# A graph layer's edge loop: sums for two quads of edges at once, turned by transposes; five gather buffers; 16-bit target rows; the loop's beginning in another order

## The chip, the cores and the metric

One Trainium2 (trn2) chip; the kernel runs on one of its cores. The time is that of one execution on the device in microseconds (us). Before the change three runs gave 1251.51, 1255.97 and 1258.99 us (median 1255.97). A changed kernel counts as faster or slower by its median against that.

## The reference, cut to what matters

Three layers in a row on 3125 nodes of 256 features: a graph attention layer over 53125 edges, a linear attention ("mix") layer, and a mixture of eight experts. The change is in the first, whose edge part is:

```python
q = x_norm @ Wq.T + bq;  k = x_norm @ Wk.T + bk;  v = x_norm @ Wv.T + bv
dk = silu(edge_attr @ Wdk.T + bdk);  dv = silu(edge_attr @ Wdv.T + bdv)
attn = silu(sum(q[dst] * k[src] * dk, axis=1)) * cosine_cutoff(edge_weight)
agg = segment_sum(v[src] * dv * attn[:, None], dst, num_segments=N)
out = x + agg @ Wo.T + bo
```

The edges are sorted by `dst`, so neighbouring edges add into neighbouring rows of `agg`.

## The kernel before, in words

Three stages. The node stage (0 to about 165 us) makes the tables `kv_table` (k and v of a node, 512 fp32) and `parts_table` (q, in three bf16 parts) in device memory, and the widths of the edge windows. The edge loop (about 165 to 985 us) does all edges and, woven in, the mix layer for 13 pairs of row tiles (class `Pairs`) and the routing to experts (class `Routing`). The expert stage fills the rest.

The edge loop (`build_near_edges`) goes over 104 real quads; a quad is 4 x 128 edges whose target rows lie within a window of 42 rows from `base_i[q]`. Each engine runs its own program of slots, `slot(i, r, k)` with i = 8r + k; a round r has eight slots, k = 0 to 7, and in a round one pair of row tiles passes through the mix layer (`side_work`). The engines meet by semaphores alone, so the order of the work is that of the code in each `slot`. For quad q:

- SP loads, for two quads at a time, the source indices `idx`, the attributes `attr` and the target rows `row` (`load`, L1100 to L1103, one semaphore `half_in`), and for each quad the window of q (`load_window`).
- POOL gathers the k and v rows of the edges with four indirect DMAs of 128 rows of 2 KB into buffer q mod 4 of `arena` (`gathers`, L1150), once the sum of quad q - 4 is done (`sum_done`).
- PE makes the edge projections (`project`, L1187 and L1188) two slots ahead of its own index, in two halves with side work between them, and the target's q by a product with the 0/1 matrix `pick` (`query`, L1196). ACT takes silu of the projections into `dkv` (L1338).
- DVE, in slot q - 1, multiplies k and v by them (L1438), takes the dot products with q (`scores`, L1444), makes `pick` for quad q + 2 (`picks`, L1453), the 0/1 matrix `give` of edge against row in the window (`hots`, L1419) and the weight of each edge (`gates`, L1424). ACT scales `give` by the weights (L1330).
- PE, in slot q + 1, sums: `sums` (L1204) multiplies `give` with the v rows. `give` has 64 columns, so a product fills 64 of the 128 output rows; chunks 0 and 2 go to the lower half of `banks[4]`, 1 and 3 to the upper half. ACT copies the 128 x 256 result into `total` (L1377). `turn` (L1212) multiplies it with `stack`, two unit matrices above each other, which adds the halves and transposes at once. DVE adds the 128 x (2 x 64) result into the transposed accumulator `agg` at a column read from `base_i` (`gathered`, L1428 and L1432), and PE may sum the next quad only after that (`agg_done`), since both use `banks[4]`.

Each slot of PE runs: sums, first half of the projection, side product, second half, turn, `gate_matmul` (k = 4) or `places` (k = 6) for the routing, query, late side product. The routing's answers are read by DVE in the same slot (`logit`, L892; `settle`, L999). `rounds` runs `prepare` (the mix layer's constants, heads masks and the first denominators), the slots before -1, `opening`, and then the rest. `agg` is cleared by a POOL memset (L1170) ahead of the gathers. After the loop PE, ACT and DVE finish the last two pairs one after the other.

## Time and profile before

| | |
|---|---|
| median of three runs | 1255.97 us |
| profiled execution, its own time | 1253.07 us |
| its span, first to last instruction | 1251.3 us |
| PE, DVE, ACT, POOL busy | 1116.9, 881.9, 604.1, 651.8 us |
| edge loop, first to last L1438 | 184.9 to 965.7 us |
| granted clock, mean | 0.966 |
| DMA | 222.25 MB |

An engine's busy time counts its computing instructions; waiting is the rest. PEld is PE's loading of weights and lies beside its products. L numbers are lines of the kernel. In the views `A <-B` behind a time reads: A idled so long, and B ended it; `issue` means that nothing in the profile shows what ended it. A group `xN | a, b | c <-D d` has N instructions, a us busy together, b ns mean for one, c us idle ahead of them, of which D ended d. One fp32 product is two instructions.

### The profile page before, as it was taken

The page shows a single profiled execution, that of the slowest core. Times are in us where ns is not written, and L with a number is a line of the kernel's source. Part 1 is how long each engine was busy: PE and PEld are TensorE (multiplying, and loading weights), DVE is VectorE, ACT ScalarE, POOL GpSimd, SP SyncE. Part 2 cuts the span into 40 slices and gives each one's busy share as a digit, 9 for nine tenths or more (in the row PEclk, how much of TensorE's full clock was granted, in tenths as well). Part 3 has the DMA queues.
Part 4 walks back from the last instruction along what each step waited for, and adds up shares of the span by engine and source line. Part 5 has one row for each costly group of instructions (what it writes and reads, how often), then busy time and mean ns, then how long its engine had stood idle before and what let it go on. Part 6 is the DMA issues. An engine that isn't in the chain of part 4 may idle for free.

```text
span 1251.3 us, 19368 instructions
## 1 busy us (share of the span) xinstructions
PE 1116.9 (89%) x5742; PEld 695.2 (56%) x5742; DVE 881.9 (70%) x2552; ACT 604.1 (48%) x1480; POOL 651.8 (52%) x592
## 2 busy tenths in 40 slices
PE   5999968988999998989898989898979559999996
PEld 3777744554555554545454545454545436666664
DVE  4877747787887888887878887878787504545444
ACT  2454326565665656565656565656565322222220
POOL 2434456576657567676757676767674102222222
PEclk9999978999999999999999999999998769999998
DMA  9674356776777767676767676767675312243420
GB/s 269 216 248 154 134 174 197 205 229 205 226 204 224 214 191 220 202 219 195 221 186 216 198 213 200 212 200 214 189 219 161 127 38 91 89 106 96 132 71 1
DMA packets 134538, 222.25 MB, mean 178 GB/s; under 512 B 33484, under 2 KB 87140, under 8 KB 134424
## 3 DMA queue, kind: packets, MB, share of 16 engines
q0 software_dynamic: 38960, 112.32, 30.9%
q1 hardware_dynamic: 95464, 108.61, 27.9%
q8 instruction: 48, 0.79, 0.3%
q14 instruction: 66, 0.54, 0.1%
HBM read 191.25 MB, written 33.69 MB: 180 GB/s over the span
## 4 chain that ended last, share of the span: by engine, by line
PE 48%; DVE 22%; issue 6%; ACT 5%; DMA 3%; DVEq 2%; POOL 1%; SPq 0%; POOLq 0%; ACTq 0%
PE bank L2120 9%; PE bank L2130 8%; DVE arena L1438 8%; PE bank L1188 7%; PE bank L731 7%; PE bank L1204 5%; DVE arena L1444 4%; PE bank L1187 3%; PE bank L1212 2%; PE bank L740 2%; DMA arena<-kv_table,f_idx 2%; ACT f_dkv L1338 2%; DVEq L1428 1%; POOL arena L1150 1%; PE bank L1196 1%
## 5 line engine op out<-in xcount | busy, mean ns | idle before, releaser
L1150 POOL DMA_INDIRECT arena<-kv_table,f_idx x416 | 499.9, 1202 | 254.6 <-issue 112.0
L1338 ACT ACTIVATE f_dkv<-bank 128x512 f32<-128x512 f32 x416 | 224.7, 593 | 113.2 <-PE bank L1188 113.0
L1438 DVE TENSOR_TENSOR arena<-arena,f_dkv 128x2048 f32<-128x2048 f32 x104 | 237.3, 2282 | 19.1 <-DMA arena<-kv_table,f_idx 17.9
L1188 PE MATMUL bank<-w_side,f_attr 64*128 64x512 f32 x832 | 217.4, 598 | 0.0
L1204 PE MATMUL bank<-arena,f_give 128*64 128x256 f32 x832 | 117.5, 403 | 46.6 <-DVE f_agg_turned L1432 45.3
L1444 DVE CUSTOM_DVE_ANT_0 arena<-bank,arena 128x256 f32<-128x256 f32 x416 | 151.6, 421 | 3.6
L2050 POOL DMA_INDIRECT out_rows<-x_ans,x_target x32 | 49.9, 1561 | 194.0 <-DVEq L2086 194.0
L2130 PE MATMUL bank<-arena,x_mid 128*128 128x256 f32 (+2 forms) x528 | 113.0, 373 | 0.0
L1330 ACT ACTIVATE f_give<-f_give,f_gate 128x64 f32<-128x64 f32 x416 | 110.0, 346 | 0.2 <-DVE f_gate L1424 0.2
L2120 PE MATMUL bank<-x_cols,arena 128*128 128x489 f32 x256 | 108.5, 583 | 0.7 <-ACT x_cols L2093 0.7
L1204 PEld LDWEIGHTS bank<-arena,f_give 128*64 128x64 f32 x832 | 57.3, 140 | 87.9 <-issue 73.4
L2130 PEld LDWEIGHTS bank<-arena,x_mid 128*128 128x128 f32 (+1 forms) x528 | 95.2, 185 | 17.6 <-issue 3.5
L1212 PEld LDWEIGHTS bank<-f_stack,f_total 128*128 128x128 f32 x416 | 54.8, 191 | 79.0 <-issue 75.1
L2099 ACT ACTIVATE x_mid<-bank,x_b1s 128x489 f32<-128x489 f32 x64 | 42.8, 668 | 113.8 <-PE bank L2120 113.8
L2075 DVE TENSOR_TENSOR x_ans<-bank,x_b 128x256 f32<-128x256 f32 (+2 forms) x33 | 13.8, 417 | 107.3 <-PE bank L2130 103.8
L1188 PEld LDWEIGHTS bank<-w_side,f_attr 64*128 64x128 f32 x832 | 85.7, 196 | 6.3 <-issue 2.0
L1187 PE MATMUL bank<-b_parts,b_ones 64*128 64x512 bf16 x416 | 83.9, 393 | 0.0
L2120 PEld LDWEIGHTS bank<-x_cols,arena 128*128 128x128 f32 x256 | 49.4, 193 | 55.7 <-issue 54.1
L1432 DVE TENSOR_TENSOR f_agg_turned<-f_agg_turned,bank 128x128 f32 x104 | 30.0, 289 | 70.0 <-PE bank L1212 40.2
L1384 ACT ACTIVATE f_gate<-f_score 128x4 f32<-128x4 f32 x104 | 21.4, 206 | 119.1 <-DVE f_score L1444 119.1
L1196 PE MATMUL bank<-f_window,f_pick 126*128 126x256 bf16 x416 | 67.6, 272 | 11.8 <-DVE f_score L1444 10.2
L1212 PE MATMUL bank<-f_stack,f_total 128*128 128x64 f32 x416 | 68.8, 288 | 1.2 <-ACT f_total L1377 1.2
(231 smaller groups left out, 1732.4 us busy)
## 6 DMA issues: line engine op xcount, KB each, us to landing
f_row<-in_dst_row SPq DMA_DIRECT2D x52, 504.0 KB
arena<-in_e_w SPq DMA_DIRECT2D x16, 1024.0 KB, 5.3
f_attr<-in_attr_pair SPq DMA_DIRECT2D x52, 256.0 KB
arena<-kv_table,f_idx POOLq DMA_INDIRECT x416
f_window<-parts_table SPq DMA_DIRECT2D x104, 63.0 KB
kv_table<-n_kv SPq DMA_DIRECT2D x25, 256.0 KB, 2.0
parts_table<-n_parts SPq DMA_DIRECT2D x25, 192.0 KB, 1.9
slots<-n_zeros SPq DMA_DIRECT2D x16, 258.0 KB, 3.6
```

Source lines behind the costliest of these rows:

```text
L731: last = self.nc.tensor.matmul(self.bank[:, (m % 2) * D:(m % 2 + 1) * D], self.w1[:, k, m * P:(m + 1) * P], rhs, start=(k == 0), stop=(k = ...
L1150: g.indirect_dma_start(kv[:, (place % RING) * QUAD + j, :], None, kv_table, bass.IndirectOffsetOnAxis(ap=idx[:, (place // 2) % RING, (plac ...
L1187: nc.tensor.matmul(out_, b_ones[part, :], b_parts[part, :], start=True, stop=False)
L1188: nc.tensor.matmul(out_, attr[part, (n // 2) % 2, at:at + P], w[part, :], start=False, stop=True).then_inc(proj_done, 1)
L1204: last = nc.tensor.matmul(banks[4][half, 0:D], give[:, k % 2, j, :], kv[:, (k % RING) * QUAD + j, D:2 * D], start=(j < 2), stop=(j >= 2))
L1212: last = nc.tensor.matmul(banks[4][:, D + k * SIDE:D + (k + 1) * SIDE], total[:, k * P:(k + 1) * P], stack[:, :], start=True, stop=True)
L1330: last = a.activation(give[:, n % 2, j, :], give[:, n % 2, j, :], ACT.Copy, scale=gate[:, n % 2, j:j + 1])
L1338: a.activation(dkv[:, (n % 2) * QUAD + j, :], banks[PROJ_BANKS[j]][:, :], ACT.Silu).then_inc(silu_done, 1)
L1438: d.tensor_tensor(here, here, dkv[:, (n % 2) * QUAD:(n % 2 + 1) * QUAD, :], ALU.mult).then_inc(mul_done, 1)
L1444: last = d.tensor_tensor_reduce(out=mine, in0=banks[2 + half][:, (j % 2) * D:(j % 2 + 1) * D], in1=mine, scale=1.0, scalar=0.0, op0=ALU.mu ...
L2120: last = nc.tensor.matmul(banks[2 + f % 2][:, 0:CAP], x.w1[h][:, k, f * P:(f + 1) * P], cols[:, h, k, 0:CAP], start=(k == 0), stop=(k == K ...
L2130: last = nc.tensor.matmul(banks[4 + (c + k) % 2][0:n, lo:hi], mid[:, f, c * P:c * P + n], x.w2[h][:, f, lo:hi], start=(f == 0), stop=(f == ...
```

## The change

1. *Sums of two quads.* `summed(i)` names the quads that PE sums in slot i: two in odd slots (i - 2 and i - 1), none in even ones, and the last quad alone at the end. One quad's four products go to the lower 64 rows of `banks[4]`, the other's to the upper. Two transposes (`nc.tensor.transpose` with `ident`) turn the 128 x 256 result; DVE adds each half at its own place, both in the even slot behind, ahead of the picks. `stack` and its load are gone.
2. *Fifth gather buffer* (`RING` 4 to 5): a tile `spare` beside the four in `arena`; POOL's waits for sums count pairs (`sums_until`). `give` gets three buffers.
3. *16-bit target rows.* In the node stage DVE copies the rows to int16, SP stores them in a table `short_rows`, and the loop's row load and `pick` read that.
4. *Beginning.* `prepare` stands behind slots -3 and -2 and `opening` behind slot -1; DVE's `heads_vector` stays first. POOL's memset of `agg` is gone; ACT clears `agg` with two activations in `prepare`.
5. `gate_matmul` goes from slot 4 to 3, `places` from 6 to 5; DVE's `logit` and `settle` stand before the picks. Some tiles share memory (`w_shared`), to make room.

```diff
         def rounds(slot, before, after, prepare, opening):
 
-            prepare()
             for i in range(-before, -1):
                 slot(i, 0, i)
+            prepare()
+            slot(-1, 0, -1)
             opening()
-            for i in range(-1, NR * RQ + after):
+            for i in range(NR * RQ + after):
...
+        def kv(q):
+            at = q % RING
+            return arena[:, at * QUAD:(at + 1) * QUAD, :] if at < RING - 1 else spare[:, :, :]
+
+        def summed(i):
+            if i == QUADS_ALL:
+                return (LAST,)
+            return tuple(q for q in (i - 2, i - 1) if real(q)) if i % 2 and 0 < i < QUADS_ALL else ()
+
+        def sums_until(q):
+            return (q + 1) // 2 + 1
...
-                sp.dma_start(row[0:KW, side, :], v["dst_row"][one_, at * P:(at + UC) * P].to_broadcast([KW, UC * P]))\
+                sp.dma_start(row[0:KW, side, :], v["short_rows"][2 * u:2 * u + 2, :].rearrange("g e -> (g e)").unsqueeze(0).to_broadcast([KW, UC * P]))\
...
-                    g.wait_ge(sum_done, i + 1)
+                    g.wait_ge(sum_done, sums_until(i))
...
-                g.memset(agg[:, :, :], 0.0).then_inc(zero_made, 1)
...
-            def sums(q, k):
-                t.wait_ge(give_ready, q + 1)
-                ready(t, agg_done, q)
+            def sums(i):
+                quads = summed(i)
+                t.wait_ge(give_ready, quads[-1] + 1)
+                ready(t, agg_done, quads[0])
                 for j in range(QUAD):
-                    half = slice((j % 2) * SIDE, (j % 2 + 1) * SIDE)
-                    last = nc.tensor.matmul(banks[4][half, 0:D], give[:, k % 2, j, :], kv[:, (k % RING) * QUAD + j, D:2 * D],
-                                            start=(j < 2), stop=(j >= 2))
+                    for half, q in enumerate(quads):
+                        last = nc.tensor.matmul(banks[4][half * SIDE:(half + 1) * SIDE, 0:D], give[:, q % GIVES, j, :], kv(q)[:, j, D:2 * D],
+                                                start=(j == 0), stop=(j == QUAD - 1))
                 last.then_inc(sum_done, 1)
...
-                    last = nc.tensor.matmul(banks[4][:, D + k * SIDE:D + (k + 1) * SIDE], total[:, k * P:(k + 1) * P], stack[:, :],
-                                            start=True, stop=True)
+                    last = nc.tensor.transpose(banks[4][:, k * P:k * P + n], total[0:n, k * P:(k + 1) * P], v["ident"][0:n, 0:n])
...
                 def prepare():
+                    for k in range(KB):
+                        a.activation(agg[:, k, :], pairs.eps[:, 0:1].to_broadcast([P, ROWS]), ACT.Copy, scale=0.0).then_inc(zero_made, 1)
                     pairs.w.heads_scalar(a, banks[5])
...
+                for half, q in enumerate(summed(i)):
+                    ready(d, agg_done, q)
+                    here = agg[:, :, bass.ds(firsts[half], SIDE)]
+                    d.tensor_tensor(here, here, turned[:, :, half, :], ALU.add).then_inc(agg_done, 1)
...
                 side_work(r, k, False)
+                if k == 4 and r >= 3:
+                    pairs.logit(d, r - 3)
+                if k == 6 and r >= 4:
+                    route.settle(d, r - 4)
+                if summed(i - 1):
+                    gathered(i - 1)
                 if real(i + 3):
                     picks(i + 3, r, k + 3)
```

In the rows of order below line numbers are those of each kernel, so the same work has two: L1204 and L1224 are the sums, L1212 and L1233 the turn, L1187/L1188 and L1206/L1207 the projection, L1196 and L1215 the query, L731 and L740 the product with `w1`, L770 and L779 `gate_matmul`. PE, from the second half of the projection in slot 3 to the sums of the slot behind, before:

```order
L1187 MATMUL bank<-b_parts,b_ones 128x512
L1188 MATMUL bank<-w_side,f_attr 128x512
L1212 MATMUL bank<-f_stack,f_total 128x64 x2
L770 MATMUL bank<-w_gw,f_ht 128x8 x4
L1196 MATMUL bank<-f_window,f_pick 128x256 x4
L731 MATMUL bank<-send_all,w_w 128x256 x2
L731 MATMUL bank<-f_mix_cols,w_w 128x256 x2
L1204 MATMUL bank<-arena,f_give 64x256 x4
```

The same place in slot 3 now, and then the end of slot 4 with the beginning of slot 5 (a quad in `f_spare` alternates with one in `arena`):

```order
L1206 MATMUL bank<-b_parts,b_ones 128x512
L1207 MATMUL bank<-w_side,f_attr 128x512
L1233 MATMUL bank<-ident,f_total 128x128 x2
L779 MATMUL bank<-w_gw,f_ht 128x8 x4
L1215 MATMUL bank<-f_window,f_pick 128x256 x4
L740 MATMUL bank<-send_all,w_w 128x256 x2
L740 MATMUL bank<-f_mix_cols,w_w 128x256 x2
```

```order
L1207 MATMUL bank<-w_side,f_attr 128x512
L1215 MATMUL bank<-f_window,f_pick 128x256 x4
L740 MATMUL bank<-send_all,w_w 128x256 x2
L740 MATMUL bank<-f_mix_cols,w_w 128x256 x2
L1224 MATMUL bank<-f_spare,f_give 64x256
L1224 MATMUL bank<-arena,f_give 64x256
```

The sums of slot 4 are gone and those of slot 5 are doubled; the turn is two transposes against `ident`, in odd slots alone; `gate_matmul` (L770 before, L779 now) stands in slot 3 instead of 4.

DVE in slot 6, from the weights of the gates (L1424) through the routing (`settle`, L999 to L1004) to the addition into `agg`, before:

```order
L1424 TENSOR_TENSOR f_gate<-f_gate,cut 128x4
L999 COPY r_carry<-r_carry 128x8
L1000 TENSOR_TENSOR r_place<-r_hot,bank 128x16
L1001 TENSOR_REDUCE r_pos<-r_place 128x2
L1002 TENSOR_SCALAR r_off<-r_pos 128x2
L1003 TENSOR_TENSOR r_off<-r_off,r_pick 128x2
L1004 TENSOR_TENSOR r_put<-r_off,r_pos 128x2
L1428 TENSOR_LOAD base_i
L1428 ISA x2
L1432 ISA
L1432 TENSOR_TENSOR f_agg_turned<-f_agg_turned,bank 128x2x64
```

Now, from the last of `settle` (L1013) on; L1456 are register loads, L1482 is the pick, L1446 `hots`, L1451 `gates`:

```order
L1013 TENSOR_TENSOR r_put<-r_off,r_pos 128x2
L1456 TENSOR_LOAD base_i
L1456 ISA x2
L1456 TENSOR_LOAD base_i
L1456 ISA x2
L1461 ISA
L1461 TENSOR_TENSOR f_agg_turned<-f_agg_turned,bank 128x2x64
L1461 ISA
L1461 TENSOR_TENSOR f_agg_turned<-f_agg_turned,bank 128x2x64
L1482 TENSOR_SCALAR f_pick<-f_row,lane_at 126x512
L1446 TENSOR_TENSOR f_give<-f_count,rel 128x256
L1451 TENSOR_TENSOR f_gate<-f_gate,cut 128x4
```

Two loads and two additions stand together ahead of the picks; before, one of each stood behind the gates.

ACT at the loop's beginning, before and now (L1359 now is the silu that is L1338 before):

```order
L642 ACTIVATE w_m<-bank 128x512
L779 ACTIVATE f_z<-bank,w_eps 128x128
L1338 ACT_TABLE_LOAD
L1338 ACTIVATE f_dkv<-bank 128x512 x4
L784 ACTIVATE f_mix_rows<-bank 128x512
```

```order
L1359 ACT_TABLE_LOAD
L1359 ACTIVATE f_dkv<-bank 128x512 x4
L1417 ACTIVATE f_agg_turned<-w_eps 128x3328 x2
L651 ACTIVATE w_m<-bank 128x512
L788 ACTIVATE f_z<-bank,w_eps 128x128
```

The clearing of `agg` stands behind the silus of the first quad and ahead of the copy of `m` that PE's denominators wait for.

## Rows read from the trace of the kernel before

**Rows 1.** The page, parts 1 and 2: busy us, share, instructions; the granted clock by slices.

```profile
PE 1116.9 (89%) x5742; PEld 695.2 (56%) x5742; DVE 881.9 (70%) x2552; ACT 604.1 (48%) x1480; POOL 651.8 (52%) x592
...
PEclk9999978999999999999999999999998769999998
```

**Rows 2.** One round: us; PE, PEld, DVE, ACT, POOL busy; clock; DMA share; GB/s.

```profile
732.00:793.70 61.70, 55.85 (x326) 32.68 (x324) 50.95 (x155) 37.17 (x96) 42.65 (x35) 1.00 0.70 207
```

**Rows 3.** Groups by line, whole span.

```profile
L1150 POOL DMA_INDIRECT arena<-kv_table,f_idx x416 | 499.9, 1202 | 254.6 <-issue 112.0 <-PE bank L1204 105.9 <-DMA f_row<-in_dst_row 36.7
...
L1438 DVE TENSOR_TENSOR arena<-arena,f_dkv 128x2048 f32<-128x2048 f32 x104 | 237.3, 2282 | 19.1 <-DMA arena<-kv_table,f_idx 17.9 <-ACT f_dkv L1338 0.8
...
L1338 ACT ACTIVATE f_dkv<-bank 128x512 f32<-128x512 f32 x416 | 224.7, 593 | 113.2 <-PE bank L1188 113.0
...
L1204 PE MATMUL bank<-arena,f_give 128*64 128x256 f32 x832 | 117.5, 403 | 46.6 <-DVE f_agg_turned L1432 45.3
...
L1212 PE MATMUL bank<-f_stack,f_total 128*128 128x64 f32 x416 | 68.8, 288 | 1.2 <-ACT f_total L1377 1.2
...
L1453 DVE TENSOR_SCALAR f_pick<-f_row,lane_at 126x512 bf16<-126x512 int32 x104 | 49.9, 480 | 0.0
...
L1377 ACT ACTIVATE f_total<-bank 128x256 f32<-128x256 f32 x104 | 39.6, 381 | 58.9 <-PE bank L1204 58.9
...
L1432 DVE TENSOR_TENSOR f_agg_turned<-f_agg_turned,bank 128x128 f32 x104 | 30.0, 289 | 70.0 <-PE bank L1212 40.2 <-issue 29.7
...
L722 PE MATMUL bank<-ident,f_mix_rows 128*128 128x128 f32 x52 | 9.0, 298 | 0.0
```

**Rows 4.** Waits of DVE for PE: us in total, times, longest.

```profile
DVE logits L892 <- PE bank L770: 25.6, 12, 3.3
...
DVE r_carry L999 <- PE bank L1024: 16.1, 9, 2.0
```

**Rows 5.** Instructions in order of time, round 9: start us, us, engine, line.

```profile
731.97 2.23 DVE L1438 TENSOR_TENSOR arena<-arena,f_dkv 128x2048 f32<-128x2048 f32 x1
...
737.59 2.28 DVE L1438 TENSOR_TENSOR arena<-arena,f_dkv 128x2048 f32<-128x2048 f32 x1
...
746.57 2.28 DVE L1438 TENSOR_TENSOR arena<-arena,f_dkv 128x2048 f32<-128x2048 f32 x1
...
752.70 1.08 PE L1204 MATMUL bank<-arena,f_give 128*64 128x256 f32 x8
...
769.69 1.08 PE L1204 MATMUL bank<-arena,f_give 128*64 128x256 f32 x8
...
776.29 2.29 DVE L1438 TENSOR_TENSOR arena<-arena,f_dkv 128x2048 f32<-128x2048 f32 x1
...
784.79 0.29 DVE L1432 TENSOR_TENSOR f_agg_turned<-f_agg_turned,bank 128x128 f32 x1 [0.65 <-issue]
...
786.25 2.29 DVE L1438 TENSOR_TENSOR arena<-arena,f_dkv 128x2048 f32<-128x2048 f32 x1
...
793.72 2.23 DVE L1438 TENSOR_TENSOR arena<-arena,f_dkv 128x2048 f32<-128x2048 f32 x1
```

**Rows 6.** The chain of waits, PE slot 6: start us, us, what.

```profile
776.42 1.08 PE bank L1204 x8
777.50 0.33 PE bank L1187 x2
777.83 0.86 PE bank L1188 x4
778.69 1.92 PE bank L740 x8
```

**Rows 7.** In order of time at the loop's beginning.

```profile
165.53 5.36 DVE L637 TENSOR_SCALAR w_k_blocks<-w_head_rows,k_sum 128x64 f32<-128x64 f32 x4
...
190.25 2.23 DVE L1438 TENSOR_TENSOR arena<-arena,f_dkv 128x2048 f32<-128x2048 f32 x1
```

**Rows 8.** The chain of waits, a landing.

```profile
589.76 9.48 DMA arena<-kv_table,f_idx
```

More of the change, by code:

```diff
@@ L88, in __init__ @@
         self.diag, self.widest = b("diag", [P, 2, GROUPS]), b("widest", [P, 1])
-        self.need = b("need", [P, 1])
+        self.need, self.short = b("need", [P, 1]), b("short", [P, QUAD * P], i16)
         self.rows_in, self.own, self.diag_ready, self.spread_done = (
@@ L95, in load, with store @@
         sp.dma_start(self.need[:, :], self.v["need"]).then_inc(self.rows_in, 16)
+    def store(self, sp, signal):
+        sp.wait_ge(self.own, 6)
+        sp.dma_start(self.v["short_rows"], self.short[0:GROUPS, :]).then_inc(signal, 16)
     def spans(self, d):
@@ L105, in spans @@
         own.link(d.tensor_tensor(span[:, :], span[:, :], low[:, :], ALU.subtract))
+        own.link(d.tensor_copy(self.short[0:GROUPS, :], rows[0:GROUPS, :]))
         own.link(d.tensor_scalar(self.need[:, :], self.need[:, :], low[:, 0:1], float(P), ALU.is_gt, ALU.mult))
@@ L116, in take @@
         v, widest = self.v, self.widest
-        own = Own(d, self.own, 7)
+        own = Own(d, self.own, 8)
         d.wait_ge(self.spread_done, 1)
@@ L274, in _ @@
                     mix.load_layer(sp)
+                if c == 5:
+                    windows.store(sp, x_out)
                 if c == 6:
@@ L1046, in build_near_edges @@
     KW = PARTS * WIN
-    RING = 4
+    RING, GIVES, IDS = 5, 3, 4
     ctx = ExitStack()
@@ L1120, in slot @@
                     n = (k + 5) // 2
-                    load(r * (RQ // 2) + n, n % 2, n % RING)
+                    load(r * (RQ // 2) + n, n % 2, n % IDS)
                 if k == 2 and r >= 2:
@@ L1267, in slot @@
             def slot(i, r, k):
-                if real(i - 1):
-                    sums(i - 1, k - 1)
+                if k == 7 and r + 1 == NR:
+                    t.wait_ge(pairs.logit_done, r - 1)
+                if summed(i):
+                    sums(i)
                 if real(i + 2):
@@ L1274, in slot @@
                     project(i + 2, r, k + 2, 1)
-                if real(i - 1):
-                    turn(i - 1)
-                if k == 4 and r >= 3:
+                if summed(i):
+                    turn(i)
+                if k == 3 and r >= 3:
                     pairs.gate_matmul(t, r - 3)
                 if k == 6 and r + 1 == NR:
-                    t.wait_ge(pairs.logit_done, r - 2)
+                    t.wait_ge(agg_done, i - 1)
                     pairs.gate_matmul(t, r - 2)
-                if k == settled(r) and r >= 4:
+                if k == 5 and r >= 4:
                     route.places(t, r - 4)
@@ L1329, in gives @@
                 for j in range(QUAD):
-                    last = a.activation(give[:, n % 2, j, :], give[:, n % 2, j, :], ACT.Copy, scale=gate[:, n % 2, j:j + 1])
+                    last = a.activation(give[:, q % GIVES, j, :], give[:, q % GIVES, j, :], ACT.Copy, scale=gate[:, n % 2, j:j + 1])
                 last.then_inc(give_ready, 1)
@@ L1499, in slot @@
                     gates(i + 1, k + 1)
-                if k == 4 and r >= 3:
-                    pairs.logit(d, r - 3)
-                if k == settled(r) and r >= 4:
-                    route.settle(d, r - 4)
+                if summed(i) and i > LAST:
+                    gathered(i)
                 if k == 6 and r + 1 == NR:
                     pairs.logit(d, r - 2)
-                if real(i - 1):
-                    gathered(i - 1)
                 side_work(r, k, True)
@@ L1514, in opening @@
                     pairs.statistics(d, 0, 0)
-                    d.wait_ge(once, 32)
-                    d.wait_ge(zero_made, 1)
-                rounds(slot, 3, 1, lambda: pairs.w.heads_vector(d), opening)
+                    d.wait_ge(zero_made, KB)
+                pairs.w.heads_vector(d)
+                rounds(slot, 3, 1, lambda: None, opening)
                 n = NR - 2
```

83 lines of the change are left out of this document (42 added, 41 removed).

## The prediction, made before the changed kernel ran

> **What bounds the kernel now.** I read the page first. TensorE (PE) is busy for 89% of the span and VectorE (DVE) for 70%; the granted clock is at full speed in nearly all of the edge loop, which runs from about 185 to 966 us [rows 1]. So the next view is one full round of eight slots, 732.0 to 793.7 us: in 61.7 us PE is busy 55.9, DVE 51.0, ScalarE (ACT) 37.2, GpSimd (POOL) 42.7, the DMA engines 70% [rows 2]. Nobody is full, so the loop is held by engines that wait for each other. The groups by line show it as a ring: PE idles 45.3 us ahead of the sums (L1204) for DVE's addition into `agg` (L1432), and that addition idles 40.2 us for PE's turn (L1212) [rows 3]. DVE also waits for PE where `gate_matmul` and `places` stand late: 25.6 and 16.1 us, some 2 us in each full round [rows 4].
>
> What holds the period is read from starts along the round [rows 5]; slot k of DVE begins with its multiplication L1438, slot k of PE with its sums. DVE slot 0 to 1: 5.6 us. 1 to 2: 9.0. DVE 2 to PE 3: 6.1 (the query products wait for the scores, then ACT's copy and four transposes follow). PE 3 to 5: 17.0. PE 5 to DVE 7: 16.6 (this holds DVE's wait for `places` in slot 6). DVE 7 to the next 0: 7.5. Sum 61.8: the path lies on DVE in slots 6, 7, 0, 1, 2 and on PE in slots 3, 4, 5. Only what shortens these pieces shortens the round.
>
> **PE's part.** The turn costs 68.8/104 = 0.66 us a quad; a transpose, one instruction, 9.0/52 = 0.17 us, so two for a pair of quads are 0.35 against 1.32. The sums keep their count (832) and their alternation between the two halves of the rows: 1.1 us a quad, 2.2 a pair [rows 3]. A round then has 55.9 - 8 x 0.66 + 4 x 0.35 = 52.0 us of PE work. On the path, PE slots 3 and 4 lose two old turns and gain one new (1.32 - 0.35 = 0.97 us); sums of two quads stay, since slot 3 takes both and slot 4 none; `gate_matmul` goes from slot 4 to slot 3, both on the path: nothing. 17.0 becomes 16.0.
>
> Here a rule speaks against the change. In the round of [rows 2], twelve transposes already run and the clock is 1.00, which is the 2.4 GHz level. The Trainium skill, "TensorE: Matmul & The Clock Gate", Part 4: PE-mode transpose, says that a transpose does not count as activity for the clock gate as a product does. By that rule eight more might cost clock; by the row, they are 0.17 us pieces between products and cost none. I keep zero.
>
> The wait of PE for `agg` goes wholly: the addition of a pair stands in the even slot, the next sums a slot later, and DVE makes it before the picks. But its 45.3 us lie mostly in slots 0, 1, 2, 6 and 7, where PE is ahead: there DVE or the query products are late next. I count nothing for it beyond the pieces.
>
> **DVE's part.** Additions: 104 before and after, 0.29 us each, now two in even slots. The register load ahead of each leaves 29.7 us of idle "issue" in all, 0.3 a slot [rows 3], 0.65 in the longest as in slot 6 [rows 5]; two loads in a row cost 0.3 to 0.6 more in even slots, I take 0.3, and odd slots lose 0.3 to 0.65. The pick from 16-bit rows: 0.48 us now [rows 3]; between no gain and 0.19 (down to the 0.29 of a 128-element addition). I take 0.1, near no gain. The Trainium skill, "VectorE: DVE Perf Modes", What auto-detection actually checks, has single-source SBUF operations with all operands 16-bit at four elements a cycle, two otherwise; as an estimate by that page 0.13 us a pick. No run here shows it, and the sum would move by under 1 us a round.
>
> The pieces: slot 0 to 1: 5.6 + 0.3 + 0.3 - 0.1 = 6.1. 1 to 2: 9.0 - 0.3 - 0.65 = 8.0. DVE 2 to PE 3: 6.1 as it is (gates and addition stand behind the query's release). PE 3 to 5: 16.0. PE 5 to DVE 7 changes its route: the sums of two quads (2.2), half a projection 0.33 + 0.86, the side product 1.9, as L740's, and the other half 1.2 [rows 6], then ACT's two silus, 1.2, must pass before DVE slot 6: 7.6. DVE slot 6 is 786.25 - 776.29 = 10.0 now; its wait of 1.9 (at most 2.0 [rows 4]) goes, as `places` is a slot earlier; the second addition and load add 0.6: 8.7. Together 16.3 against 16.6. DVE 7 to 0: 7.5 - 0.3 - 0.3 - 0.1 = 6.8, but the reciprocal that opens slot 0 waits for ACT's copy behind the gives, which moves little: 7.3. Sum: 6.1 + 8.0 + 6.1 + 16.0 + 16.3 + 7.3 = 59.8, **2.0 us a round less**. Nine full rounds (4 to 12): -18. The first four rounds have less side work and most of DVE's waits for gathers (17.9 us in all [rows 3]); quad 4 no longer needs a freed buffer, and the row load is 252 KB instead of 504. I take 2.5 us each: -10.
>
> **Gathers and DMA.** The fifth buffer is spent by the pairing: quads q+5 and q+6 may be fetched only after a sum that comes later for the first of them. From the start of PE's odd slot to the multiplication that needs the first are two slots, a quarter of 59.8: 14.9 us. Needed: sums 2.2, release 0.8, four gathers at 1.2 and 0.3 between them [rows 3] = 6.0, then the landing. So 5.9 us are left for landing. The chain has one piece of 9.5 us from the start of a quad's fourth gather to the end of the landing [rows 8], 8.3 behind an issue of 1.2; most must be far shorter, since DVE waited only 17.9 us in 104 quads. Halving the row load removes about 1 MB of 12.8 MB a round (207 GB/s x 61.7 us). I take no stall. POOL's 36.7 us of waits for the row load cost nothing unless a gather is late.
>
> **Beginning and end.** POOL's memset of `agg` stretches DVE's four `k_blocks` operations to 5.4 us; that goes. But ACT now clears `agg`, behind the first silus and ahead of the copy of `m`. ACT's price: 381 ns for 256 elements, 593 for 512 [rows 3], so 0.83 ns each; 3328 elements, twice: 5.8 us. Now: `k_blocks` to 170.9, products, projection, second multiplication at 190.25 [rows 7]. Then: projection and query from about 170 to 173.5, silus to 174.5, clearing to 180.3, copy of `m` 0.6, denominators 2.1 at the lower clock, projection of quad 1 to 186, reciprocal, spread, product, copy: the second multiplication at about 194, 4 us later. Bounds: 6 later if the low clock stays for both projections; 2 earlier if the clearing hid wholly (4 - 5.8). Quad 4's gather, free to start, gives back some 2.5 of it. I take +1.5. The extra copy and DMA in the node stage lie beside PE's products: 0 to 0.5. At the end sums of quads 101 and 102 become one turn: one passage sums, ACT, turn, addition less, about 2.8 us by the starts of the last three: -3. The expert weights wait for one slot more and are hidden in the 966 to 1050 us stretch.
>
> Sum: -18 - 10 + 1.5 - 3 = -29.5, against the profiled execution's 1253.1 (span 1251.3): 1223.6. That execution lies 2.9 below the median of 1256.0; I put the time at **1225**.
>
> **Rivals.** (1) *The coupling dissolves.* With both rings cut, DVE alone sets the round: 61.7 less its waits in [rows 5] for PE, DMA and ACT (about 6) and the picks 0.8: near 55; nine times -6.5, four times -4, the ends -1.5: 1253 - 76 = 1177; half of it 1200. For it: PE would need only 52. Against: slots are uneven (PE 3 to 5 long, DVE 6 to 2 long), and buffers are two deep. (2) *The gathers take the gain*, without costing more: landings of 6.7 us stall the first quad of each pair by 0.8, two of four on the path: 61.4 a round, -4 for nine rounds, -4 for the first four, -1.5: 1244, to 1253 with a bad beginning. (3) *Slower.* The same paired burst, with landings of 8.3 us as in [rows 8]: 2.2 + 0.8 + 6.0 + 8.3 = 17.3 against 14.9: every pair's first quad late by 2.4 us, two of the four on the path; 64.6 a round, +2.8 x 9 = +25, nothing won in the early rounds, -1.5: 1277. It decides from a landing of about 6.9 us, where two stalls of 1.0 eat the 2.0. (4) *The clock*, by the page's rule: if the transposes let it fall to 1.2 GHz for one 3 to 7 us stretch in each round, PE does half its work there; 2 to 3 us x 13 and the gain is gone: about 1253. The trace has such a fall only around idle PE; no round with twelve transposes shows one.
>
> **Chances.** Forecast 0.52 (own range 1208 to 1240), rival 1 0.22, rival 2 0.16, rival 3 0.07, rival 4 0.03. The range that should hold 8 in 10 reaches into the first two rivals: **1187 to 1253**. A measurement of this kernel tells 0.5% (6 us) from no change. Faster by more: 0.52 + 0.22 and half of rival 2: 0.82. Same: half of rival 2 and rival 4: 0.11. Slower: 0.07.
>
> **What would show it.** Turns: 0.17 us a transpose, no idle before the sums for `agg`. DVE: no wait before the logits and the `r_carry` copy in full rounds. Period: 59 to 60 us between multiplications eight apart, with the path still on PE in slots 3 to 5. Gathers: few DVE waits, and these in slot 1. Start: two activations on `agg` of 2.9 us, the second multiplication near 194. Wrong if the period is under 57 (the pieces were not the path) or if DVE's gather waits exceed 20 us.

## The result, and the profile after

The changed kernel takes **1244.4 us** (median of seven runs, 1243.3 to 1245.4) against 1256.0 before: a ratio of 0.992, interval 0.990 to 0.994. It is faster by 11.6 us, where 31 us were forecast (29.5 by the sum against the profiled execution). At 0.8% this is a small gain, but the interval lies clear of no change. The direction and the range held; the size did not: more than half of the gain is missing. The profiled execution of after takes 1243.7 us, its span is 1241.6.

The page of after, busy time and the granted clock, against [rows 1]:

```profile
PE 1081.4 (87%) x5432; PEld 667.3 (54%) x5432; DVE 867.9 (70%) x2553; ACT 587.2 (47%) x1431; POOL 664.9 (54%) x591
...
PEclk9999979999999999999999999999998679999998
```

PE has 35.5 us less to do, DVE 14 us less. The work went; the time did not follow it. The groups by line answer to [rows 3]:

```profile
L1467 DVE TENSOR_TENSOR arena<-arena,f_dkv 128x2048 f32<-128x2048 f32 x84 | 191.8, 2283 | 58.0 <-ACT f_dkv L1359 43.6 <-DMA arena<-kv_table,f_idx 14.1
...
L1224 PE MATMUL bank<-arena,f_give 128*64 128x256 f32 x672 | 118.7, 426 | 10.0 <-DVE f_agg_turned L1461 10.0
...
L1482 DVE TENSOR_SCALAR f_pick<-f_row,lane_at 126x512 bf16<-126x512 int16 x104 | 36.8, 355 | 3.2 <-DMA f_row<-short_rows 3.2
...
L1461 DVE TENSOR_TENSOR f_agg_turned<-f_agg_turned,bank 128x128 f32 x104 | 30.0, 288 | 25.1 <-issue 13.8 <-PE bank L1233 4.2
...
L1233 PE MATMUL bank<-ident,f_total 128*128 128x128 f32 (+1 forms) x106 | 23.1, 300 | 1.0 <-ACT f_total L1399 1.0
```

The turns cost 23.1 us instead of 68.8, the sums wait 11.4 us for `agg` instead of 45.3, a pick takes 355 ns instead of 480. New is a wait of the multiplication L1467 for ACT's silus, 43.6 us (and 9.9 us more for the quads in `spare`), which was 0.8: in a full round 2.9 us of it lie in slot 6.

Where the 9.7 us of the span are, by four marks (start of the second multiplication, of quad 32's, of quad 103's, end of the span):

| stretch | before | after | change | forecast |
|---|---|---|---|---|
| to the second multiplication | 190.25 | 193.75 | +3.5 | +4 |
| from there to quad 32 | 222.0 | 214.6 | -7.4 | -12.5 with the gathers' part of the beginning |
| eight full rounds, 4 to 11 | 499.1 | 490.2 | -8.9 | -16 |
| last round | 54.3 | 48.9 | -5.4 | -2 |
| behind the last multiplication | 285.6 | 294.2 | **+8.6** | **-3** |

Three rows of this table miss by much: the end by 11.6 us, the full rounds by 7.1, the stretch up to quad 32 by 5.1; the last round gives back 3.4. One full round of after, number 9, cut at the points of [rows 5] (start us, us, engine, line):

```profile
721.28 2.23 DVE L1467 TENSOR_TENSOR arena<-arena,f_dkv 128x2048 f32<-128x2048 f32 x1
...
727.27 2.28 DVE L1467 TENSOR_TENSOR f_spare<-f_spare,f_dkv 128x2048 f32<-128x2048 f32 x1
...
735.81 2.29 DVE L1467 TENSOR_TENSOR arena<-arena,f_dkv 128x2048 f32<-128x2048 f32 x1
...
742.14 0.69 PE L1224 MATMUL bank<-arena,f_give 128*64 128x256 f32 x1
...
759.66 1.95 PE L1224 MATMUL bank<-arena,f_give 128*64 128x256 f32 x16
...
767.12 2.29 DVE L1467 TENSOR_TENSOR f_spare<-f_spare,f_dkv 128x2048 f32<-128x2048 f32 x1 [2.92 <-ACT f_dkv L1359]
...
773.29 0.72 DVE L1461 TENSOR_TENSOR f_agg_turned<-f_agg_turned,bank 128x128 f32 x2 [1.29 <-issue]
...
775.84 2.29 DVE L1467 TENSOR_TENSOR arena<-arena,f_dkv 128x2048 f32<-128x2048 f32 x1
...
782.95 2.23 DVE L1467 TENSOR_TENSOR arena<-arena,f_dkv 128x2048 f32<-128x2048 f32 x1
```

The pieces, forecast and measured: DVE 0 to 1, 6.1 and 6.0; 1 to 2, 8.0 and 8.5; DVE 2 to PE 3, 6.1 and 6.3; **PE 3 to 5, 16.0 and 17.5**; PE 5 to DVE 7, 16.3 and 16.2; DVE 7 to 0, 7.3 and 7.1. Only PE 3 to 5 is off by more than 0.6 us, and its first line tells why: a product of the sums takes 0.69 us at 742.14 and the sixteen together 3.4, while in slot 5 they take 1.95. The windows (us; PE, PEld, DVE, ACT, POOL busy; clock; DMA share; GB/s) of slot 2 and the start of slot 3:

```profile
735.80:741.70 5.90, 2.96 (x17) 1.43 (x18) 5.69 (x17) 2.99 (x9) 4.70 (x4) 1.00 0.80 246
741.70:745.10 3.40, 3.40 (x17) 1.83 (x17) 3.23 (x7) 0.54 (x3) 3.08 (x2) 0.50 0.87 256
```

In slot 2, PE is busy half of the time, and then the clock is at its lower level, 1.2 GHz, for 3.4 us. In round 9 of before, slot 2 still held the sums and the turn of a quad, and the clock stayed. Its window:

```profile
746.60:752.70 6.10, 4.53 (x27) 2.02 (x23) 5.64 (x18) 3.43 (x11) 4.88 (x5) 1.00 0.90 253
```

But round 9 is not all of before. Of its eight full rounds three, numbers 4, 7 and 11, have such a stretch too (at 426.1, 627.5 and 876.7 us), each of 3.4 us. Rounds 7 and 8 of before, and the stretch in round 7:

```profile
599.26:662.74 63.48, 57.19 (x325) 32.82 (x322) 51.16 (x155) 36.81 (x96) 42.50 (x34) 0.97 0.68 206
662.74:724.49 61.75, 55.91 (x327) 32.67 (x325) 51.06 (x155) 37.16 (x96) 43.08 (x34) 1.00 0.70 206
627.48:630.90 3.42, 3.42 (x16) 1.43 (x14) 3.35 (x9) 1.29 (x4) 1.32 (x2) 0.50 0.94 285
```

After has a stretch in seven of the eight full rounds, all but round 5. The profiled executions are typical: the granted clock over the whole span is 0.956 to 0.960 in all seven runs of after, and 0.961 to 0.970 in the runs of before that were timed beside the experiments. The windows of rounds 5 to 7 of after:

```profile
471.39:530.88 59.49, 52.18 (x304) 30.04 (x300) 49.86 (x156) 35.41 (x92) 43.98 (x34) 1.00 0.68 199
530.88:591.90 61.02, 53.70 (x304) 30.82 (x300) 50.09 (x155) 35.30 (x92) 45.10 (x34) 0.97 0.66 195
591.90:653.03 61.13, 53.82 (x304) 30.82 (x300) 50.11 (x155) 35.30 (x92) 45.21 (x34) 0.97 0.66 195
```

(Rounds 8 to 11 take 61.1 to 61.7 us, with the clock as in the last.) With the clock at 2.4 GHz throughout, round 5 of after has 52.2 us of PE work and takes 59.5 us; forecast were 52.0 and 59.8. Most of the others lose 1.6 us. Compared with the clock up in both kernels, a round gains 2.3 us (61.75 to 59.49), a little more than the 2.0 forecast. Eight such gains would be 18.1 us; measured are 8.9. Of the 9.2 us between, four more stretches of 1.6 us are about 6.4 (an estimate). The rest lies in rounds that are longer for another reason: about 1.9 us in round 4 (61.4 us in experiment 7, where it has no stretch) and 0.5 and 0.4 us in rounds 9 and 10.

Round 5 also warns against too simple a rule: from 492.49 to 498.39 us its slot 2 has PE busy 2.98 of 5.9 us, as in round 9, and the clock does not fall. The idle time is followed by a fall in seven rounds and not in this one.

### The profile page after: what moved, and what is told of

Its sections match the earlier page's. It is cut to its first block, busy times and chain, and to the rows that moved or that the text cites. A ratio compares the mean times of both kernels' runs of the same rounds, so it can differ in the third digit from the quotient of the medians.

```text
span 1241.6 us, 18544 instructions
## 1 busy us (share of the span) xinstructions
PE 1081.4 (87%) x5432; PEld 667.3 (54%) x5432; DVE 867.9 (70%) x2553; ACT 587.2 (47%) x1431; POOL 664.9 (54%) x591
## 4 chain that ended last, share of the span: by engine, by line
PE 48%; DVE 19%; ACT 11%; issue 5%; DVEq 1%; DMA 1%; POOL 0%; SPq 0%; POOLq 0%; ACTq 0%
PE bank L2151 9%; PE bank L2161 8%; PE bank L740 8%; PE bank L1207 7%; DVE arena L1467 6%; PE bank L1224 6%; ACT f_dkv L1359 4%; DVE arena L1473 3%; PE bank L1206 3%; ACT f_give L1351 2%; PE bank L719 2%; DVE f_spare L1467 2%; PE bank L749 1%; PE bank L1215 1%; ACT L1359 1%
## 5 line engine op out<-in xcount | busy, mean ns | idle before, releaser
L1171 POOL DMA_INDIRECT arena<-kv_table,f_idx x336 | 423.4, 1260 | 187.4 <-issue 95.5
L1359 ACT ACTIVATE f_dkv<-bank 128x512 f32<-128x512 f32 x416 | 224.8, 595 | 112.1 <-PE bank L1207 111.9
L1467 DVE TENSOR_TENSOR arena<-arena,f_dkv 128x2048 f32<-128x2048 f32 x84 | 191.8, 2283 | 58.0 <-ACT f_dkv L1359 43.6
L1207 PE MATMUL bank<-w_side,f_attr 64*128 64x512 f32 x832 | 216.4, 595 | 0.0
L1224 PE MATMUL bank<-arena,f_give 128*64 128x256 f32 x672 | 118.7, 426 | 10.0 <-DVE f_agg_turned L1461 10.0
L1171 POOL DMA_INDIRECT f_spare<-kv_table,f_idx x80 | 104.2, 1303 | 39.0 <-issue 22.5
L1473 DVE CUSTOM_DVE_ANT_0 arena<-bank,arena 128x256 f32<-128x256 f32 x336 | 122.5, 421 | 2.9
L1215 PE MATMUL bank<-f_window,f_pick 126*128 126x256 bf16 x416 | 67.7, 273 | 33.8 <-DVE f_score L1473 33.5
L1206 PE MATMUL bank<-b_parts,b_ones 64*128 64x512 bf16 x416 | 83.7, 392 | 12.9 <-ACT f_dkv L1359 6.8
L2106 DVE TENSOR_TENSOR x_ans<-bank,x_b 128x256 f32<-128x256 f32 (+2 forms) x33 | 13.8, 417 | 108.7 <-PE bank L2161 105.1
L1207 PEld LDWEIGHTS bank<-w_side,f_attr 64*128 64x128 f32 x832 | 85.5, 195 | 6.6 <-issue 2.4
L1224 PEld LDWEIGHTS bank<-arena,f_give 128*64 128x64 f32 x672 | 64.5, 152 | 43.5 <-issue 26.1
L1215 PEld LDWEIGHTS bank<-f_window,f_pick 126*128 126x128 bf16 x416 | 34.3, 101 | 85.8 <-issue 67.0
L522 PE MATMUL bank<-n_w_gnn,send_all 128*128 128x256 f32 (+1 forms) x200 | 68.9, 486 | 0.8 <-DVEq L404 0.8
```

What stands on the lines that cost most here:

```text
L1171: g.indirect_dma_start(kv(q)[:, j, :], None, kv_table, bass.IndirectOffsetOnAxis(ap=idx[:, (q // 2) % IDS, at:at + 1], axis=0)).then_inc(r ...
L1206: nc.tensor.matmul(out_, b_ones[part, :], b_parts[part, :], start=True, stop=False)
L1207: nc.tensor.matmul(out_, attr[part, (n // 2) % 2, at:at + P], w[part, :], start=False, stop=True).then_inc(proj_done, 1)
L1215: nc.tensor.matmul(banks[2 + j // 2][:, (j % 2) * D:(j % 2 + 1) * D], pick[0:KW, n % 2, j * P:(j + 1) * P], window[0:KW, n % 2, :], start= ...
L1224: last = nc.tensor.matmul(banks[4][half * SIDE:(half + 1) * SIDE, 0:D], give[:, q % GIVES, j, :], kv(q)[:, j, D:2 * D], start=(j == 0), st ...
L1359: a.activation(dkv[:, (n % 2) * QUAD + j, :], banks[PROJ_BANKS[j]][:, :], ACT.Silu).then_inc(silu_done, 1)
```

## The experiments

Each ratio is to the kernel before, timed on the same chip; for after it is 0.992. "The stretch" is the 3.4 us with the granted clock at 1.2 GHz, half of the upper level.

**1. Query products of slot 2 twice** (`fill`): work for PE where it idles.

```diff
-  nc.tensor.matmul(banks[2 + j // 2]..., pick[...], window[...]).then_inc(q_done, 1)
+  for k in range(2 * QUAD):    # only in slot 2
+      last = nc.tensor.matmul(banks[2 + j // 2]..., pick[...], window[...])
+      if k >= QUAD: last.then_inc(q_done, 1)
```

> The changed kernel with the four query products of slot 2 run twice (the second set carries the signal; the result is the same). Theory (clock): pairing took the sums and the turn out of slot 2, so TensorE idles there and its clock is at half for 3.4 us at the start of slot 3, on the path; 0.9 us of products more in that idle time keep the clock: no stretch at half clock in rounds 4 to 11, PE 3 to 5 is 16.3 instead of 17.5 us, the round 59.9 instead of 61.1, the time about 1234. Rival (the clock is a bystander): the stretches go or stay, but the round stays at 61.1 and the time at 1244.

1241.1 us, 0.990 (0.987 to 0.992). Of rounds 5 to 11 two have no stretch, where after has one such round, so the time hardly moved; but these two took 59.5 and 60.0 us, the others 61.0 to 62.4. That more products would do more was a guess, tried next.

**2. The same, three times each, in slots 1 and 2** (`fill2`).

> The changed kernel with the four query products of slots 1 and 2 run three times each (the last set carries the signal; the result is the same), 16 products more a round, 1.0 us ahead of each of two waits of TensorE. In the kernel with slot 2 doubled, rounds without a stretch at half clock took 59.5 and 60.0 us and rounds with one 61.1 to 62.4. Theory (clock): now the stretch is gone from nearly all of rounds 4 to 11, these rounds take 59.5 us, and the time is about 1233. Rival (what ends 1.5 us sooner is something that comes with the clock only by chance, or the products themselves delay the path): rounds stay near 61.

1235.3 us, 0.984 (0.982 to 0.986). Three of rounds 5 to 11 have no stretch. Windows of rounds 5 to 8 (columns as above):

```profile
471.17:531.93 60.76, 55.07 (x319) 32.60 (x316) 50.12 (x155) 35.33 (x92) 44.87 (x34) 0.97 0.65 197
531.93:592.93 61.00, 55.17 (x320) 32.42 (x316) 50.13 (x156) 35.33 (x92) 45.09 (x34) 0.97 0.65 194
592.93:652.43 59.50, 53.66 (x319) 31.64 (x316) 49.84 (x155) 35.44 (x92) 43.77 (x34) 1.00 0.66 199
652.43:711.93 59.50, 53.68 (x320) 31.66 (x316) 50.01 (x155) 35.47 (x92) 46.56 (x34) 1.00 0.67 198
```

The same code takes 59.5 us with the clock up and about 61 with the stretch, and more products make the kernel faster. My "nearly all rounds" was wrong, the price of 1.5 us right. Of the 9 us gained on after, 3 lie behind the last multiplication, where nothing was changed.

**3. Turns by plain products** (`turnmul`): rival 4's trigger, by itself.

```diff
-  last = nc.tensor.transpose(banks[4][:, k * P:k * P + n], total[0:n, ...], v["ident"][0:n, 0:n])
+  last = nc.tensor.matmul(banks[4][:, k * P:k * P + n], total[0:n, ...], v["ident"][0:n, 0:n], start=True, stop=True)
```

> The changed kernel with each turn made by two plain products against the identity in place of two transposes, same shapes, same result. Forecast's rival 4 (transposes do not count for the clock as products do): with products the stretches at half clock at the start of slot 3 go in most rounds; the turns cost about 0.6 us more each, two of the four on the path, so rounds are 59.5 + 1.0 = 60.5 and the time about 1241. Theory (what lets the clock fall is idle TensorE in slot 2, whatever turned the sums in slot 1): the stretches stay in most rounds, which take 61.1 + 1.0 = 62.1, and the time is about 1256.

1251.4 us, 0.997 (0.996 to 0.999). Each of rounds 5 to 11 still has its stretch: that the turns are transposes is not what lets the clock fall. My price was too high: a turn costs 0.72 instead of 0.44 us (38.0 against 23.1 us in all), the round 61.4 instead of 61.1. The span is 7.4 us longer: 0.7 to the second multiplication, 2.5 to quad 32, 1.9 in the eight full rounds, 1.7 in the last, 0.6 behind it. The part up to quad 32 and the last round each hold 3.4 us more at half clock than in after, so not all of that is the price of the products.

**4. All but the pairing** (`nopair`): sums, turn with `stack` and addition of one quad a slot as before, and the gate products, `places`, `logit` and `settle` back at their places; five buffers, 16-bit rows and the new beginning stay. (The first edit of it:)

```diff
-  return tuple(q for q in (i - 2, i - 1) if real(q)) if i % 2 and 0 < i < QUADS_ALL else ()
+  return (i - 1,) if real(i - 1) else ()
```

> The changed kernel without the pairing: sums, copy, turn by products with the stack and addition of one quad in each slot, gate products and places where they were before; the fifth buffer, the 16-bit rows and the new beginning stay. Theory: the pairing was worth little net: 14.4 us in rounds 4 to 12 less 8.6 lost behind the last multiplication, of which the picks and the fifth buffer hold part; so this kernel is at 1245 to 1250, with a tail of 285.6 us behind the last multiplication as before and rounds of about 61.0. Rival: the pairing brought all of the gain; rounds are 61.8 as before and the time is 1253 to 1257.

1252.0 us, 0.999 (0.997 to 1.001): no change to be told. The rival was right. DVE's waits for gathers are gone but for the first (9.6 us in all, 8.2 of them at the start), and the picks are shorter, yet eight full rounds take 497.8 us (499.1 before) and the first four from the second multiplication 219.9 (222.0). Those waits were not what held the rounds. Parts 2 to 4 of the change together pay nothing without the pairing: the second multiplication starts 4.8 us later than before, and the parts of the loop and the end behind it give back 6.1 us in all. Three of its eight full rounds have a stretch at half clock, as many as before, so the seven come with the pairing and the moves that belong to it.

**5. Four gather buffers with the pairing** (`ring4`).

```diff
-    RING, GIVES, IDS = 5, 3, 4
+    RING, GIVES, IDS = 4, 3, 4
```

> The changed kernel with four gather buffers. Theory: with pairs a gather is freed up to a slot later, and only the fifth buffer hides that; with four, from the start of a pair's sums (2.2 us, release 0.8, one quad's gathers 2.7 or more, landing) to the multiplication that needs them is one slot of 7.5 us, so DVE waits 3 to 6 us for the gathers of every second quad: rounds 70 to 80 us, the time 1350 to 1450. Rival: gathers land so fast (they cost the kernel before 17.9 us in 104 quads) that it costs 1 us a pair: about 1300.

1402.4 us, 1.118 (1.115 to 1.122), as expected. DVE's waits for gathers (us in total, times, longest):

```profile
DVE arena L1467 <- DMA arena<-kv_table,f_idx: 110.9, 36, 8.2
DVE f_spare L1467 <- DMA f_spare<-kv_table,f_idx: 108.6, 25, 6.0
```

So the fifth buffer, which brought no gain to be seen without the pairing (experiment 4), is worth 158 us under it: it pays for the later release. Not all of the 158 us are waits for gathers: the clock is down for 177 us between the second and the last multiplication, where it is 34 us in after.

**6. `agg` cleared first** (`clearfirst`): ACT's two clearings ahead of its first silus.

> The changed kernel with ACT's two operations that clear agg put ahead of its first silus, where it waits 5.6 us for the first projection, instead of between them and the copy of m. Theory: the clearing (2 x 2.98 us) stands alone on the way to the second multiplication, so that starts at about 188 instead of 193.75 and the time falls by 5.5 us to about 1239. Rival: behind it the gathers or the low clock are as late; the second multiplication starts at 191 to 192 and the time falls by 2 or less.

1240.5 us, 0.989 (0.987 to 0.992), its interval just overlapping after's. The second multiplication starts at 194.25, no earlier. The copy of `m` comes 3.4 us sooner (175.9 against 179.3), but DVE stands in its first multiplication's wait for the first gather until 179.0, `z` follows at 183.4, and the products behind it then run at the lower clock. The theory fell: the clearing was not alone on that path. What of the +3.5 us each of gather, order and clock holds stays open. The span is 3.1 us shorter than after's all the same, in places that the edit does not touch: 1.6 us up to quad 32 and 1.7 behind the last multiplication. So a difference of 3 us between two of these kernels may have nothing to do with the edit.

**7. Last gate products a slot later** (`tail7`), behind the turn, so that they need not wait for DVE's addition; their logits, `highest` and the exponentials follow a slot later.

```diff
-                if k == 6 and r + 1 == NR:
-                    t.wait_ge(agg_done, i - 1)
+                if k == 7 and r + 1 == NR:
+                    t.wait_ge(pairs.logit_done, r - 2)
                     pairs.gate_matmul(t, r - 2)
```

> The changed kernel with the last round's second gate products moved from slot 6, where TensorE waits 3.6 us for the addition into agg, to slot 7 behind the turn; their logits, the choice of the highest and the exponentials follow a slot later. Theory: that wait holds w2 and the sums of quads 101 and 102 back, so from the last multiplication to the last addition is 19.4 instead of 23.0 us and the time 3 us less, 1241. Rival: the sums then wait for the gives and the same addition, or the later routing ends later, and the end comes when it did: 1244.

1239.1 us, 0.988 (0.986 to 0.990). From the last multiplication to the last addition are 17.7 us instead of 23.0, to the span's end 288.9 instead of 294.2: 5.3 less where 3 were expected. More than the wait went: in those 17.7 us the clock is down for 3.4 us, against 10.3 of 23.0 in after.

The end of after (in order of time) shows the chain:

```profile
953.58 0.72 DVE L1461 TENSOR_TENSOR f_agg_turned<-f_agg_turned,bank 128x128 f32 x2 [1.29 <-issue]
...
954.36 1.88 PE L779 MATMUL bank<-w_gw,f_ht 128*128 128x8 f32 x8 [3.57 <-DVE f_agg_turned L1461]
...
956.09 3.76 PE L749 MATMUL bank<-w_w,w_shared 128*128 128x256 f32 x8
...
959.78 2.10 PE L1224 MATMUL bank<-arena,f_give 128*64 128x256 f32 x16
...
965.44 0.71 DVE L1461 TENSOR_TENSOR f_agg_turned<-f_agg_turned,bank 128x128 f32 x2 [1.27 <-issue]
...
966.31 3.02 PE L1224 MATMUL bank<-arena,f_give 128*64 128x256 f32 x8 [3.51 <-DVE f_agg_turned L1461]
...
970.40 0.29 DVE L1461 TENSOR_TENSOR f_agg_turned<-f_agg_turned,bank 128x128 f32 x1 [4.25 <-PE bank L1233]
```

PE waits 3.6 us at L779, works at half clock from 953.3 (L749: 3.8 us instead of 2.0), sums the last pair, and the last quad's sums wait again for the pair's addition, 3.5 us. Before, the same way took 14.4 us, of which 6.5 at half clock. From the last addition's start to the end of the span it is 271.2 us in both kernels, so the whole +8.6 us lies in this chain.

**8. Register loads behind the multiplication** (`hoist`).

```diff
   d.tensor_tensor(here, here, dkv[...], ALU.mult).then_inc(mul_done, 1)
+  firsts = firsts_of(q - 2)
   d.wait_ge(mul_done, q + 1)
```

> The changed kernel with DVE's register loads for the additions placed right behind the multiplication, ahead of the wait for it, instead of ahead of the additions. Theory: the loads then run beside the 2.3 us of the multiplication and the idle `issue` time ahead of the additions goes (1.29 us in slot 6, 0.35 in slot 0, 0 to 0.3 in slots 2 and 4); slots 6 and 0 are on the path, so a round falls by 1.6 us, 20 us in all, to about 1225. Rival: the loads are not seen to run beside the multiplication (they wait for the engine to be empty), the idle time moves ahead of the scores, where it hurts more: 1244 to 1255.

1230.3 us, 0.980 (0.978 to 0.982): 14 us, where 20 were expected. The idle time does go:

```profile
765.55 0.72 DVE L1464 TENSOR_TENSOR f_agg_turned<-f_agg_turned,bank 128x128 f32 x2
...
775.17 0.95 DVE L840 RECIPROCAL f_z<-f_z 128x128 f32<-128x128 f32 x1 [1.04 <-ACT f_z L788]
```

Slot 6 falls from 8.7 to 7.45 us, but the reciprocal behind slot 7 now waits 1.04 us for ACT instead of 0.2, and slot 7 grows from 7.1 to 7.9. Rounds take 59.0 us with the clock up and 60.8 with the stretch (three and four of rounds 5 to 11). So at the same clock the loads themselves are worth 0.3 to 0.5 us a round. Much of the rest is the clock again: from the second to the last multiplication there are six stretches instead of ten, about 7 us by 1.7 each (an estimate), and all five runs have a mean clock of 0.965 to 0.967 against after's 0.956 to 0.960. Why moving the loads took four stretches away, the runs do not show.

**9. Pairs in even slots** (`even2`): quads 0 and 1, 2 and 3, to 102 and 103. The sums then stand in slots 0, 2, 4 and 6 and the additions in 1, 3, 5 and 7, and no quad is left over. With them `gate_matmul` goes to slot 4, `places` to 6, `logit` to 5 and `settle` to 7.

```diff
-            if i == QUADS_ALL:
-                return (LAST,)
-            return tuple(q for q in (i - 2, i - 1) if real(q)) if i % 2 and 0 < i < QUADS_ALL else ()
+            return (i - 2, i - 1) if i % 2 == 0 and 0 < i <= QUADS_ALL else ()
...
-            return (q + 1) // 2 + 1
+            return q // 2 + 1
```

> The changed kernel with the pairs shifted by one quad: quads 0 and 1, 2 and 3, ..., 102 and 103 are summed in even slots, their additions in odd slots; gate products in slot 4, logits in 5, places in 6, settling in 7; the wait for agg ahead of wo moves by one quad. Theory: it is the place of the sums that spoilt the pairing. In slot 2 they fill TensorE's idle time (no stretch at half clock), in slot 5 they no longer stand ahead of the projection for which DVE waits 2.9 us in slot 6, and at the end there is one turn less: round 61.1 to about 58.5, tail 294.2 to about 286, time about 1213. Rival (the parity does not matter, DVE's additions and the settling just wait in other slots): rounds stay within 0.5 of 61.1, only the tail falls: about 1237.

**1200.0 us, 0.957** (0.954 to 0.959), 44 us less than after. Full rounds take 57.5 to 58.4 us, and 281.1 us pass behind the last multiplication. The stretches at half clock do not vanish: four of rounds 5 to 11 have one, around the start of slot 2, and take 58.2 to 58.4 us, the other three 57.7 to 58.1. Nor does the wait for the silus: in most rounds the one in slot 6 falls only from 2.9 to about 2.45 us, and slot 7 has a new one of up to 1.0 us. The gain of the rounds is measured; which of the moves makes it is not separated here.

**10. Experiments 8 and 9 together** (`evenhoist`).

> Both edits: pairs in even slots and the register loads right behind the multiplication. In the kernel with even pairs the idle time ahead of the additions was 1.29 us in slot 7, 0.71 in slot 1, 0.24 and 0.14 in slots 3 and 5. Theory: slots 7 and 1 are on the path (TensorE's sums wait for these additions for 1.3 and 2.0 us), so a round falls by 2.0 us, to about 56; the time from 1200 to about 1177. Rival: TensorE's slots 3 to 6 hold the round and take half of it back: 1188.

1198.8 us, 0.955 (0.953 to 0.957): next to nothing over 9, neither theory nor rival. Slot 7 falls from 9.9 to 8.6 us, but now each of rounds 5 to 11 has its stretch and takes 57.9 to 58.0 us; the one full round without it, round 4, takes 55.9. Slot 2 and what follows:

```profile
712.20:717.60 5.40, 3.20 (x18) 1.27 (x16) 5.22 (x16) 2.96 (x8) 4.48 (x4) 1.00 0.66 204
717.60:721.00 3.40, 3.18 (x10) 1.39 (x10) 3.33 (x9) 1.70 (x6) 3.10 (x2) 0.50 0.80 217
```

**11. And the query products of slots 1 and 2 three times** (`evenfill`).

> Even pairs, register loads behind the multiplication, and the query products of slots 1 and 2 three times each. Without the repeats a stretch at half clock stood at the start of slot 3 in every round from 4 to 12 (the one round without it took 55.9 us, the others 58.0). Theory (clock): the repeats fill TensorE's waits in slot 2, the stretches go, rounds take 56.2 us, and the time falls from 1199 to about 1184. Rival: the repeats stand ahead of products on the path, or the stretches stay: 1196 to 1202.

**1186.9 us, 0.945** (0.943 to 0.948): the fastest version, 57.5 us less than after. No round from 4 on has a stretch. Slot 2, and one whole round:

```profile
705.30:710.90 5.60, 3.89 (x27) 2.19 (x26) 5.39 (x18) 3.17 (x9) 4.68 (x4) 1.00 0.79 236
...
683.31:739.82 56.51, 53.74 (x317) 31.55 (x316) 49.64 (x155) 35.63 (x93) 43.28 (x35) 1.00 0.70 206
```

Rounds 5 to 11 take 56.5 us each, the eight full rounds 451.5 instead of 461.9. Round 4 takes 55.9 us here as in experiment 10, so it is 0.6 us shorter than the others by itself, and the price of a stretch is 1.5 us, not the 2.1 between rounds 4 and 5 there. This is the clean form of experiment 2: one edit, products that compute nothing new, nine stretches gone between the second and the last multiplication, and 12 us gained.

## Why the prediction was right in sign and wrong in size

*Right.* The path of [rows 5] was the path: with the clock up, the round is 59.5 us (forecast 59.8) and PE's work 52.2 (52.0), and in round 9 five of the six pieces are within 0.6. DVE's waits for logits and places went (25.6 to 4.9 us and 16.1 to 0.6). The gathers take nothing away: outside the start DVE waits 7.5 us for them. A pick costs 0.125 us less (0.1 taken). On the rule of the Trainium skill, "VectorE: DVE Perf Modes", What auto-detection actually checks, the trace agrees: 480 to 355 ns, where the estimate by that page was 0.13 us. The second multiplication starts at 193.75 (194). A transpose takes 0.22 us instead of 0.17, 0.2 us a round on the path.

*Failed: "At the end sums of quads 101 and 102 become one turn: one passage less, -3".* It was +8.6. I counted passages and not the waits that order them. The last gate products wait for the addition of quads 99 and 100, which stands in DVE's next slot behind `settle` and two register loads; the last quad stands alone behind the pair and repeats the passage; and PE, idle meanwhile, runs at half clock. Experiment 7 takes away the first wait and part of the time at half clock (-5.3); in experiment 9, where no quad is left over, the last pair's additions start 11.3 us behind the last multiplication, where the last addition started 23.0 behind it (before 14.4).

*Failed: "PE 3 to 5: 16.0", and behind it "the row ... cost none. I keep zero" on the clock.* I weighed the clock only against the transposes that come and not against the products that leave. I had read that falls lie around idle PE, and I had priced the removed sums and turns on the path, but I did not look at what slot 2 is once they are gone: 2.96 of 5.9 us busy in round 9, against 4.53 of 6.1 before. Behind it the clock falls in seven of eight rounds, 1.6 us each, where it fell in three of eight before; I kept the term at zero. That filling the idle time takes the falls away is shown by experiment 11, and in experiment 4, without the pairing, they are three again. What decides in which rounds the clock falls stays open: round 5 has the same idle slot 2 and no fall. It is rival 4's effect by another trigger: one fall in a round, 1.6 us instead of 2 to 3.

A reading of mine was wrong as well: "no round with twelve transposes shows one". Rounds 4, 7 and 11 of before do (and a round has eight transposes in the trace, not twelve). I had read round 9, which is one of the clean ones, and the tenths of the page do not show a stretch of 3.4 us. Had I windowed all eight rounds, I would have seen that the clock falls in full rounds too, and that they average 62.4 us and not 61.7. The rule of the Trainium skill, "TensorE: Matmul & The Clock Gate", Part 4: PE-mode transpose, does not account for the falls: with products in place of the transposes the falls stay (experiment 3). Whether the rule holds where transposes are most of PE's work, no run here shows.

*Too large: "The first four rounds ... 2.5 us each: -10".* With the second multiplication as the mark they gave 7.4, and 2.1 of it without the pairing (experiment 4). DVE's waits for gathers there went without shortening the rounds by as much; what else held them was not looked for. The credit of 2.5 us for quad 4's early gather cannot be told from this. The last round made up 3.4 us. No run shows why: that part of the total was luck.

*The other rivals.* The coupling did not dissolve here, but the place of the sums and of what moves with them was worth more than the whole change: even slots take 3 us more out of a round (1.7 with the clock up in both), and its 55 us were nearly reached in the end, with 56.5. The wait of 2.9 us for the silus in slot 6 was in the piece PE 5 to DVE 7 and taken as given; the other parity, which leaves about 2.45 us of it, was not thought of. Rival 2 did not come, and rival 3 comes only with four buffers.

## What to carry over

Work taken off an engine leaves a gap somewhere: ask not only what is shorter on the path but where TensorE will now idle, and what its clock does in the next slot. Of a pairing, work through both parities and the last, odd member before pricing it. Register loads that stand ahead of a short instruction cost idle time, up to 1.29 us a slot here; behind a long one, ahead of the wait for it, they did not, though only 0.3 to 0.5 us a round of that reached the round's length. And before crediting an edit with a gain, count the stretches at half clock in both kernels, over all rounds and not in one.

## What the runs showed of the hardware

- The same code took 59.5 us in the round without a stretch and mostly 61.1 in those with one, and 8 redundant products in each of two slots more than paid for themselves (58.0 to 56.5 us a round). Half-idle slots do not always bring a fall: round 5 of after has none, and experiment 2 has three rounds without and four with one by the same code.
- Two register loads ahead of DVE's additions left 1.29 us of `issue` behind short instructions; behind a 2.3 us multiplication all additions together had 1.3 us of it, against 13.8.
- With the new beginning the longest wait of DVE for a gather, at the loop's first, was 7.9 to 8.4 us in every kernel; before, where the first multiplication started at 184.87 us instead of about 178, no wait for a gather was over 2.5 us. With four buffers later waits are frequent: 219.5 us in all, in 61 waits.
